# Behind two attentions: routing by scattered token numbers instead of scattered rows, on one core

## The chip, the cores and the metric

The kernel runs on one core of a Trainium2 chip. The metric is the device time in microseconds of one launch. The kernel before takes 1447.7 us, the median of three runs (1446.02 to 1453.16).

## The reference, cut to what matters

```python
x = x + xattn(layernorm(x), ctx, ctx, Wq, bq, Wk, bk, Wv, bv, Wo, bo)   # x, ctx: [16, 256, 256] f32, 16 heads of 16
h0 = layernorm(x)
# second attention: rmsnorm, qkv with 4 kv heads, rope, causal mask
r = h0 + attn(rmsnorm(h0, ln1_w)) @ wo.T
h = rmsnorm(r, ln2_w).reshape(-1, 256)            # T = 4096 tokens
logits = h @ gate_w.T                             # 8 experts
topw, topi = top_k(softmax(logits), 2); topw /= topw.sum(-1)
for e in range(8):
    out += ((silu(h @ w1[e].T) * (h @ w3[e].T)) @ w2[e].T) * wfull[:, e:e+1]   # hidden width 512
x = x + (r + out)
```

The residual of the outer sum is folded into `r` by the kernel. Each of the 4096 tokens goes to two of the eight experts, so there are 8192 choices to be computed.

## The kernel before, in words

All is float32. The program is a row of stages; each stage is one block in which every engine has its own hand-written list of instructions, and a barrier of all engines stands between two blocks.

`build` first fills constants on GpSimd, and ScalarE issues one store that fills the array `xs` with zeros (L1718). `project_and_attend` and `attend_again` are the two attentions; the second one ends by storing `r` and `h2` (the normed tokens) to DRAM in `store` (L745 to L749) and keeps the logits in SBUF. What follows is the part that the change touches.

**Weights.** A block of its own in `build` (L1725 to L1731): ScalarE issues 16 loads, all of `w13` (8 of 1 MB) and `w2` (8 of 0.5 MB), into SBUF. The next block starts when ScalarE has issued the last.

**Route** (`route`). VectorE runs a chain of small operations on [128, 32, 8] that finds each token's two experts, its place in an array sorted by expert (`rows`), each tile's expert (`expert`) and the two weights (`weight`). Experts' parts are padded to whole tiles of 128 rows, so `TILES` = 72 tiles hold all 8192 choices.

**Dispatch** (`dispatch`). SyncE loads the 32 tiles of `h2` (L1422); GpSimd scatters each twice by `rows` into `xs` (L1429), 64 indirect DMAs of 128 rows of 1 KB.

**Experts** (`experts`). For each of 72 tiles: load x from `xs` (L1476), transpose on TensorE (`turn_x`, L1559), copy by ScalarE, gate and up matmuls (`up`, L1582), Silu on ScalarE, product on VectorE (L1516), transpose (`turn_g`, L1568), copy by ScalarE, down matmuls (`down`, L1592), copy `y` on VectorE (L1509), store to `ys` by SyncE (L1481). The order on TensorE within step j is turn_g(j-1), up(j), turn_x(j+1), down(j-1). `up` and `down` each read the tile's expert number into a register first (`expert_of`, L1572). SyncE loads tile u+2 as soon as turn_x(u) is done. The middle 70 steps are a hardware loop of two steps a turn.

**Combine** (`combine`). For each of 32 tiles of tokens GpSimd gathers its two rows of `ys` by `rows` (L1649, 64 indirect DMAs), SyncE loads `r` (L1634), VectorE multiplies and adds twice (L1659, L1664), SyncE stores `out` (L1638).

Of the kernel before, what the change touches and what calls it, by code (L numbers as in the profile page):

```python
# [14 lines left out]
P = 128  # L15
# [15 lines left out]
TILES = 2 * NT + E  # L31
# [551 lines left out]
def attend_again(nc, dram, const):  # L583
# [45 lines left out]
    with ExitStack() as ctx:  # L629
# [78 lines left out]
        with nc.Block() as block:  # L708
            @block.sync
            def _(sp):  # L710
# [34 lines left out]
                def store(b):  # L745
                    sp.wait_ge(r_out, b + 1)
                    sp.dma_start(dram["r"][b].rearrange("(t p) d -> p t d", p=P), r_[b % 2][:]).then_inc(r_stored[b % 2], 16)
                    sp.wait_ge(h2_out, b + 1)
                    sp.dma_start(dram["h2"][b].rearrange("(t p) d -> p t d", p=P), h2[b % 2][:]).then_inc(h2_stored[b % 2], 16)  # L749
# [545 lines left out]
def route(nc, dram, const):  # L1295

    with ExitStack() as ctx:
# [28 lines left out]
        with nc.Block() as block:  # L1326
            @block.vector
            def _(dve):
# [61 lines left out]
                link(v.reciprocal(const["weight"][:, 0, :], den[:]))  # L1390
                link(tt(const["weight"][:, 1, :], ex[:], const["weight"][:, 0, :], ALU.mult))

            @block.scalar
            def _(act):
                act.wait_ge(diffed, 1)
                nc.scalar.activation(ex[:], diff[:], ACT.Exp).then_inc(exped, 1)
# [11 lines left out]
def dispatch(nc, dram, const):  # L1408

    RING = 4  # L1410
    with ExitStack() as ctx:
        h = [ctx.enter_context(nc.sbuf_tensor(f"p7_h{k}", [P, D], F32)) for k in range(RING)]
        sems = Sems(nc, ctx, "p7")
        h_in, sent = (sems.some(n, RING) for n in ("h_in", "sent"))
        h2 = dram["h2"].rearrange("b (t p) d -> (b t) p d", p=P)
        with nc.Block() as block:
            @block.sync
            def _(sp):
                for t in range(NT):
                    if t >= RING:  # L1420
                        sp.wait_ge(sent[t % RING], 32 * (t // RING))
                    sp.dma_start(h[t % RING][:], h2[t]).then_inc(h_in[t % RING], 16)  # L1422

            @block.gpsimd
            def _(pool):
                for t in range(NT):
                    pool.wait_ge(h_in[t % RING], 16 * (t // RING + 1))
                    for k in range(2):
                        nc.gpsimd.indirect_dma_start(  # L1429
                            dram["xs"], bass.IndirectOffsetOnAxis(ap=const["rows"][:, k, t:t + 1], axis=0), h[t % RING][:], None,  # L1430
                            bounds_check=TILES * P - 1).then_inc(sent[t % RING], 16)
                for k in range(RING):
                    pool.wait_ge(sent[k], 32 * (NT // RING))

        sems.clear()


def experts(nc, dram, const):

    LOOPS = (TILES - 2) // 2  # L1440
    with ExitStack() as ctx:
        def sb(name, shape, dt=F32):
            return ctx.enter_context(nc.sbuf_tensor(f"p8_{name}", shape, dt))
# [5 lines left out]
        x = [sb(f"x{s}", [P, D]) for s in range(2)]  # L1449
# [4 lines left out]
        y = [sb(f"y{s}", [P, D]) for s in range(2)]  # L1454
        px, pg, pu, pgT = banks.take([P, DC, P]), banks.take([P, FF]), banks.take([P, FF]), banks.take([P, FC, P])
        py = [banks.take([P, D]) for s in range(2)]
        (x_in, x_turned, xT_out, gate_done, up_done, silu_out, g_out, g_turned, gT_out, down_done, y_out, y_stored) = (
            sems.two(n) for n in ("x_in", "x_turned", "xT_out", "gate_done", "up_done", "silu_out", "g_out", "g_turned", "gT_out",
                                  "down_done", "y_out", "y_stored"))

        xs = dram["xs"].rearrange("(j p) d -> j p d", p=P)
        ys = dram["ys"].rearrange("(j p) d -> j p d", p=P)

        def steps(eng, step):

            step(0, 0)
            with eng.Fori(0, LOOPS) as i:
                for u in (1, 2):
                    step(i, u)
            step(0, TILES - 1)  # L1470

        with nc.Block() as block:
            @block.sync
            def _(sp):
                def load(i, u):
                    sp.dma_start(x[u % 2][:], xs[2 * i + u]).then_inc(x_in[u % 2], 16)  # L1476

                def store(i, u):
                    sp.wait_ge(y_out[u % 2], i + u // 2 + 1)
                    carry(sp, const)  # L1480
                    sp.dma_start(ys[2 * i + u], y[u % 2][:]).then_inc(y_stored[u % 2], 16)  # L1481

                def step(i, u):
                    if u + 2 < TILES and not (u == 2 and False):
                        sp.wait_ge(x_turned[u % 2], i + u // 2 + 1)
                        carry(sp, const)
                        load(i, u + 2)
                    if u > 0:
                        store(i, u - 1)

                load(0, 0)
                load(0, 1)
                step(0, 0)
                with sp.Fori(0, LOOPS - 1) as i:
                    for u in (1, 2):
                        step(i, u)
                for u in (TILES - 3, TILES - 2, TILES - 1):
                    step(0, u)
                store(0, TILES - 1)
                for s in range(2):  # L1500
                    sp.wait_ge(y_stored[s], 16 * TILES // 2)

            @block.vector
            def _(dve):
                def out(i, u):
                    s, n = u % 2, i + u // 2
                    dve.wait_ge(down_done[s], n + 1)
                    dve.wait_ge(y_stored[s], 16 * n)
                    nc.vector.tensor_copy(y[s][:], py[s][:]).then_inc(y_out[s], 1)  # L1509

                def step(i, u):
                    s, n = u % 2, i + u // 2
                    dve.wait_ge(up_done[s], n + 1)
                    dve.wait_ge(silu_out[s], n + 1)
                    dve.wait_ge(g_turned[s], n)
                    nc.vector.tensor_tensor(g[s][:], pu[:], sg[s][:], ALU.mult).then_inc(g_out[s], 1)  # L1516
                    if u > 0:
                        out(i, u - 1)

                steps(dve, step)  # L1520
                out(0, TILES - 1)

            @block.scalar
            def _(act):
                def gT_copy(i, u):
                    s, n = u % 2, i + u // 2
                    act.wait_ge(g_turned[s], n + 1)
                    act.wait_ge(down_done[s], n)
                    nc.scalar.copy(gT[s][:], pgT[:]).then_inc(gT_out[s], 1)  # L1529

                def xT_copy(i, u):
                    s, n = u % 2, i + u // 2
                    act.wait_ge(x_turned[s], n + 1)
                    act.wait_ge(up_done[s], n)
                    nc.scalar.copy(xT[s][:], px[:]).then_inc(xT_out[s], 1)  # L1535

                def step(i, u):
                    s, n = u % 2, i + u // 2
                    if u > 0:
                        gT_copy(i, u - 1)  # L1540
                    act.wait_ge(gate_done[s], n + 1)
                    act.wait_ge(g_out[s], n)
                    nc.scalar.activation(sg[s][:], pg[:], ACT.Silu).then_inc(silu_out[s], 1)
                    if u < TILES - 1:
                        xT_copy(i, u + 1)

                xT_copy(0, 0)
                steps(act, step)
                gT_copy(0, TILES - 1)

            @block.tensor
            def _(pe):
                def turn_x(i, u):
                    s, n = u % 2, i + u // 2
                    pe.wait_ge(x_in[s], 16 * (n + 1))
                    if u > 0:
                        pe.wait_ge(xT_out[1 - s], i + (u - 1) // 2 + 1)
                    for c in range(DC):
                        mm = nc.tensor.transpose(px[:, c, :], x[s][:, c * P:(c + 1) * P], const["ident"][:])  # L1559
                    mm.then_inc(x_turned[s], 1)  # L1560

                def turn_g(i, u):
                    s, n = u % 2, i + u // 2
                    pe.wait_ge(g_out[s], n + 1)
                    if u > 0:
                        pe.wait_ge(gT_out[1 - s], i + (u - 1) // 2 + 1)
                    for f in range(FC):
                        mm = nc.tensor.transpose(pgT[:, f, :], g[s][:, f * P:(f + 1) * P], const["ident"][:])  # L1568
                    mm.then_inc(g_turned[s], 1)

                def expert_of(i, u):
                    return pe.value_load(const["expert"][0:1, bass.ds(2 * i + u, 1)], min_val=0, max_val=E - 1)  # L1572

                def up(i, u):
                    s, n = u % 2, i + u // 2
# [194 lines left out]
```

## Time and profile before

| what | value |
|---|---|
| median of the runs | 1447.7 us |
| the profiled execution's own time | 1458.43 us |
| its span in the trace | 1456.7 us |
| granted TensorE clock, mean of the span | 0.872 of full speed |
| busy: TensorE matmul / weight load | 1106.2 us (76%) / 732.9 us (50%) |
| busy: VectorE / ScalarE / GpSimd | 663.0 us (46%) / 529.6 us (36%) / 421.3 us (29%) |
| HBM read / written | 57.72 MB / 44.04 MB |

Read from the page's 40 slices, the stages stand one behind the other: first attention to about 365 us, second attention to 795 us, weights and routing to 840 us, dispatch to 926 us, experts from 933 to 1363 us, combine to the end. Only in the attentions and the experts is TensorE busy.

### The profile page before, as it was taken

How to read it: one execution, taken by the hardware profiler on the slowest of the kernel's cores; microseconds unless marked ns; L12 is line 12 of the kernel's file. 1: busy time of each engine (PE TensorE's matmuls, PEld its weight loads, DVE VectorE, ACT ScalarE, POOL GpSimd, SP SyncE). 2: the span in 40 equal slices, each digit the busy share in tenths (PEclk: the TensorE clock that was granted, in tenths of full speed). 3: DMA queues.
4: the chain of work that ended last, by engine and by line, in shares of the span. 5: the costliest groups of instructions: out<-in, count | busy, mean ns of one | idle time of the engine just before them, and what ended most of it. 6: DMA issues, size and time to landing. Idle time of an engine off the chain costs nothing. (4 is left out here: it accounts for less than half of the span.)

```text
span 1456.7 us, 24312 instructions
## 1 busy us (share of the span) xinstructions
PE 1106.2 (76%) x7380; PEld 732.9 (50%) x7381; DVE 663.0 (46%) x2134; ACT 529.6 (36%) x1147; POOL 421.3 (29%) x735
## 2 busy tenths in 40 slices
PE   1799999997468899999996000299999999999300
PEld 1566666653345677776664000166666666666200
DVE  4688888870347788888732300011211121111233
ACT  0256666664113576666553000022222222222000
POOL 3211122100424567665443067300000000000376
PEclk9999999996578999999887555599999999999755
DMA  9998888740354566544502844211111111111366
GB/s 325 155 138 136 135 136 136 104 62 23 92 93 82 82 123 124 99 97 87 89 32 80 310 133 152 75 40 47 43 43 47 47 43 43 47 47 43 101 196 179
DMA packets 123391, 148.08 MB, mean 102 GB/s; under 512 B 16928, under 2 KB 98720, under 8 KB 123296
## 3 DMA queue, kind: packets, MB, share of 16 engines
q1 hardware_dynamic: 101520, 108.10, 37.5%
q10 hardware_dynamic: 15632, 22.02, 4.3%
q0 software_dynamic: 6144, 16.79, 3.6%
q8 instruction: 48, 0.79, 0.3%
q14 instruction: 47, 0.39, 0.1%
HBM read 57.72 MB, written 44.04 MB: 70 GB/s over the span
## 5 line engine op out<-in xcount | busy, mean ns | idle before, releaser
L1582 PE MATMUL psum<-experts_w,p_xT 128*128 x576 | 262.3, 599 | 0.9 <-ACT p_xT L1535 0.5
L1516 DVE TENSOR_TENSOR p_g<-psum,p_sg 128x512 f32<-128x512 f32 x72 | 49.8, 692 | 347.4 <-PE psum L1582 347.4
L1649 POOL DMA_INDIRECT p_y<-ys,rows x64 | 65.8, 1029 | 459.9 <-PEq L1626 440.7
L289 DVE TENSOR_REDUCE s_mx<-psum 128x2 f32<-128x512 f32 x256 | 163.3, 684 | 43.2 <-PE psum L448 42.5
L382 ACT ACTIVATE s_w<-psum 128x512 f32<-128x512 f32 x256 | 138.8, 596 | 64.8 <-PE psum L461 63.9
L1582 PEld LDWEIGHTS psum<-experts_w,p_xT 128*128 128x128 f32 x576 | 104.9, 192 | 106.5 <-issue 106.5
L1016 ACT ACTIVATE s_w<-psum 128x384 f32<-128x384 f32 x256 | 112.8, 489 | 71.3 <-PE psum L1135 70.1
L1592 PE MATMUL psum<-experts_w,p_gT 128*128 x576 | 136.3, 380 | 0.8 <-ACT p_gT L1529 0.8
L780 POOL TENSOR_SCALAR_AFFINE_SELECT s_w<-s_w 128x256 f32<-128x256 f32 x256 | 100.9, 410 | 118.6 <-ACT s_w L1016 117.2
L872 DVE CUSTOM_DVE_ANT_0 s_masked_scores<-psum,mask 128x256 f32<-128x256 f32 x256 | 107.0, 418 | 37.9 <-PE psum L1122 37.8
L1592 PEld LDWEIGHTS psum<-experts_w,p_gT 128*128 128x128 f32 x576 | 103.9, 190 | 12.6 <-issue 1.5
L1559 PE MATMUL psum<-ident,p_x 128*128 128x128 f32 x144 | 27.8, 275 | 106.8 <-DMA p_x<-xs 106.8
L1121 PE MATMUL psum<-s_ks,s_qs 48*128 48x256 f32 x256 | 85.5, 381 | 26.7 <-DMA s_ks<-s_kl 13.0
L1535 ACT COPY p_xT<-psum 128x256 f32<-128x256 f32 x72 | 27.0, 374 | 205.3 <-PE psum L1559 205.3
L1559 PEld LDWEIGHTS psum<-ident,p_x 128*128 128x128 f32 x144 | 20.5, 143 | 145.3 <-issue 145.3
L1529 ACT COPY p_gT<-psum 128x512 f32<-128x512 f32 x72 | 42.2, 586 | 129.5 <-PE psum L1568 129.5
L460 PE MATMUL psum<-s_qs,s_ks 50*128 50x256 f32 x256 | 83.3, 359 | 7.7 <-ACT s_w L382 7.4
L1134 PE MATMUL psum<-s_qs,s_ks 50*128 50x256 f32 x256 | 83.2, 374 | 3.2 <-ACT s_w L1016 3.2
L1429 POOL DMA_INDIRECT xs<-p_h,rows x64 | 62.5, 977 | 72.7 <-DMA p_h<-h 54.4
L447 PE MATMUL psum<-s_ks,s_qs 48*128 48x256 f32 x256 | 77.1, 334 | 6.7 <-DVE s_mx L289 3.6
L1211 PE MATMUL psum<-s_wo,s_aT 128*128 128x256 f32 x256 | 77.2, 454 | 5.9 <-ACT s_aT L1037 5.9
L1121 PEld LDWEIGHTS psum<-s_ks,s_qs 48*128 48x128 f32 x256 | 47.5, 193 | 64.5 <-DVE s_mx L874 28.8
(190 smaller groups left out, 2303.8 us busy)
## 6 DMA issues: line engine op xcount, KB each, us to landing
s_qs<-s_qh SPq DMA_DIRECT2D x128, 128.0 KB, 4.8
xs<-zero ACTq DMA_DIRECT2D x1, 9216.0 KB, 36.2
p_x<-xs SPq DMA_DIRECT2D x72, 128.0 KB, 2.0
ys<-p_y SPq DMA_DIRECT2D x72, 128.0 KB, 1.7
s_x<-in_x SPq DMA_DIRECT2D x32, 256.0 KB, 4.2
s_qs<-s_ql SPq DMA_DIRECT2D x64, 128.0 KB, 4.5
s_ks<-s_kh SPq DMA_DIRECT2D x64, 128.0 KB, 6.6
experts_w<-in_w ACTq DMA_DIRECT2D x8, 1024.0 KB, 14.1
```

Of the source, the lines that this page charges most:

```text
L289: nc.vector.tensor_reduce(mx[u % 2][:, :, col(h)], ps0[n % SCORES][:].rearrange("p (c k) -> p c k", k=S), AX.X, ALU.max).then_inc(score_us ...
L382: nc.scalar.activation(w[h // 4][:, h % 4, :], ps2[n % EXPS][:], ACT.Exp, scale=SCALE).then_inc(exp_done, 1)
L447: return nc.tensor.matmul(out[:, 0:S], qa[:, 0:P], ka, start=True, stop=True)
L460: return nc.tensor.matmul(out[:, 0:S], ka[:, 0:P], qa, start=True, stop=True)
L780: nc.gpsimd.affine_select(out=view, in_=view, compare_op=ALU.is_ge, fill=0.0, base=0, pattern=[[0, 2], [1, P]], channel_multiplier=-1).the ...
L872: nc.vector.tensor_tensor_reduce(masked_scores[n % SCORES][:, 0:S], ps0[n % SCORES][:, 0:S], const["mask2"][:], 1.0, -3.0e38, ALU.add, ALU ...
L1016: nc.scalar.activation(w[h // 4][:, h % 4, :], ps2[n % EXPS][:, 0:W2], ACT.Exp, scale=SCALE).then_inc(exp_done, 1)
L1121: return nc.tensor.matmul(out[:, 0:S], qa[:, P:S], ka, start=True, stop=True)
L1134: return nc.tensor.matmul(out[:, 0:S], ka[:, 0:P], qa, start=True, stop=True)
L1211: mm = nc.tensor.matmul(ps1[m % RING][:, t * D:(t + 1) * D], src[:, cc, t * P:(t + 1) * P], tile[:, cc, :], start=(cc == 0), stop=(cc == D ...
L1582: mm = nc.tensor.matmul(out[:], xT[s][:, c, :], w13[:, e, c, half * FF:(half + 1) * FF], start=(c == 0), stop=(c == DC - 1))
L1592: mm = nc.tensor.matmul(py[s][:], gT[s][:, f, :], w2[:, e, f, :], start=(f == 0), stop=(f == FC - 1))
```

## The change

`TILES` becomes 71. `r` and `h2` become arrays of 4096 + 128 rows (`acc`, `h2`). The zero fill of `xs` goes. Instead of the rows themselves, dispatch scatters 16 bytes for each choice into `slots`: token number, weight, place in `ways`. The experts stage gathers its x by token number from `h2`, multiplies y by the weight on VectorE, and scatters y by place into `ways`: choice one of every token in the first 4096 rows, choice two in the next 4096, padding rows behind. The sum of `acc` and the two parts of `ways` stands at the end of the experts stage, in 8 parts of 4 rows for each partition, loaded and stored by SyncE plainly. The weights' loads move into route's block, half of them to SyncE. The hardware loop is written out.

```diff
 # build: constants, before the first attention
-                act.wait_ge(filled, 14)
-                act.dma_start(dram["xs"]..., const["zero"]...to_broadcast([P, TILES, D])).then_inc(xs_zeroed, 16)
+                for way in range(2):
+                    g.iota(const["meta"][:, :, way, 0].bitcast(I32), pattern=[[P, NT]], base=0, channel_multiplier=1).then_inc(filled, 1)
+                    g.iota(const["meta"][:, :, way, 2].bitcast(I32), pattern=[[P, NT]], base=way * TOKENS, channel_multiplier=1).then_inc(filled, 1)
+                    g.memset(const["meta"][:, :, way, 3], 0.0).then_inc(filled, 1)
+                g.memset(const["pads"][:], 0.0).then_inc(filled, 1)
+                n += 13
+                pool.wait_ge(filled, n)
+                g.iota(const["pads"][:, :, 0]...)
+                g.iota(const["pads"][:, :, 2]...)
+                act.wait_ge(filled, 24)
+                act.dma_start(dram["slots"].rearrange("(j p) c -> j (p c)", p=P), const["pads"][0:TILES]...).then_inc(const["padded"], 16)
+                for n in ("h2", "acc"):
+                    act.dma_start(dram[n][TOKENS:TOKENS + P], const["zero"][:]).then_inc(const["padded"], 16)
 # route: the weights' block of build is gone
+            @block.sync
+            def _(sp):
+                for e in range(0, E // 2):
+                    sp.dma_start(const["w13"][:, e], ...).then_inc(const["w_experts_in"], 16)
+                    sp.dma_start(const["w2"][:, e], ...).then_inc(const["w_experts_in"], 16)
             @block.scalar
+                for e in range(E // 2, E):
+                    act.dma_start(const["w13"][:, e], ...).then_inc(const["w_experts_in"], 16)
+                    act.dma_start(const["w2"][:, e], ...).then_inc(const["w_experts_in"], 16)
                 act.wait_ge(diffed, 1)
 # dispatch: SyncE's loads of h2 are gone
+                pool.wait_ge(const["padded"], 3 * 16)
                 for t in range(NT):
-                    pool.wait_ge(h_in[t % RING], 16 * (t // RING + 1))
                     for k in range(2):
                         nc.gpsimd.indirect_dma_start(
-                            dram["xs"], ...rows[:, k, t:t + 1]..., h[t % RING][:], None, ...)
+                            dram["slots"], ...rows[:, k, t:t + 1]..., const["meta"][:, t, k, :], None, ...)
 # experts
             @block.sync
+                sp.dma_start(r[:], dram["acc"][0:TOKENS].rearrange("(p n) d -> p n d", n=NT)).then_inc(r_in, 16)
+                for j in range(TILES):
+                    if j >= METAS:                                   # METAS = 4
+                        sp.wait_ge(y_sent[j % 2], 16 * ((j - METAS) // 2 + 1))
+                    sp.dma_start(meta[j % METAS][:], slots[j]).then_inc(meta_in[j % METAS], 16)
+            @block.gpsimd
+            def _(pool):
+                def gather(j):
+                    pool.wait_ge(meta_in[j % METAS], 16 * (j // METAS + 1))
+                    if j >= XS:                                      # XS = 3
+                        pool.wait_ge(x_turned, j - XS + 1)
+                    nc.gpsimd.indirect_dma_start(x[j % XS][:], None, dram["h2"], token(j), ...).then_inc(x_in[j % XS], 16)
+                gather(0)
+                gather(1)
+                for j in range(TILES):
+                    if j + 2 < TILES:
+                        gather(j + 2)
+                    pool.wait_ge(y_out, j + 1)
+                    nc.gpsimd.indirect_dma_start(dram["ways"], place(j), y[j % 2][:], None, ...).then_inc(y_sent[j % 2], 16)
             @block.vector
-                    nc.vector.tensor_copy(y[s][:], py[s][:]).then_inc(y_out[s], 1)
+                    nc.vector.tensor_scalar(y[j % 2][:], py[j % 2][:], meta[j % METAS][:, 1:2], None, ALU.mult).then_inc(y_out, 1)
 # end of experts; combine is gone
+                for s in range(2):
+                    sp.wait_ge(y_sent[s], 16 * ((TILES - s + 1) // 2))
+                fetch(0)      # both ways' rows of part n, two loads of 512 KB; fetch(n) waits for sum n - 2
+                fetch(1)
+                for n in range(PARTS):                               # PARTS = 8
+                    sp.wait_ge(sum_done, n + 1)
+                    sp.dma_start(out[:, n * ROWS:(n + 1) * ROWS], r[:, n * ROWS:(n + 1) * ROWS]).then_inc(stored, 16)
+                    if n + 2 < PARTS:
+                        fetch(n + 2)
+                for n in range(PARTS):                               # VectorE, [128, 4, 256] each
+                    dve.wait_ge(ways_in[n % 2], 32 * (n // 2 + 1))
+                    nc.vector.tensor_tensor(first[n % 2][:], first[n % 2][:], second[n % 2][:], ALU.add).then_inc(pair_added, 1)
+                    nc.vector.tensor_tensor(r[:, at], r[:, at], first[n % 2][:], ALU.add).then_inc(sum_done, 1)
```

TensorE's order and ScalarE's work in the experts stage stay; `turn_x(j)` now waits for `x_in` of GpSimd's gather, with three buffers of x instead of two.

## Rows read from the trace of the kernel before

**Rows 1.** Windows of all engines: busy us and count, clock, DMA share, GB/s.
```profile
1080.00:1350.00 270.00, 270.00 (x1020) 166.78 (x1019) 51.77 (x93) 72.44 (x140) 0.00 (x0) 1.00 0.14 45
...
800.00:820.00 20.00, 0.00 (x0) 0.00 (x0) 0.00 (x0) 0.00 (x0) 0.00 (x0) 0.50 1.05 389
```

**Rows 2.** Timeline of one expert tile: start, us, engine, line, operation.
```profile
1339.88 1.89 PE L1592 MATMUL psum<-experts_w,p_gT 128*128 x8
...
1341.82 0.42 DVE L1509 COPY p_y<-psum 128x256 f32<-128x256 f32 x1 [1.26 <-PE psum L1592]
...
1342.05 3.60 PE L1582 MATMUL psum<-experts_w,p_xT 128*128 x8
...
1345.49 0.38 PE L1559 MATMUL psum<-ident,p_x 128*128 128x128 f32 x2
...
1345.70 1.89 PE L1592 MATMUL psum<-experts_w,p_gT 128*128 x8
```

**Rows 3.** Dispatch: timeline, then the source view of L1429 (ns min/median/max).
```profile
840.72 20.42 SPq L1422 DMA_DIRECT2D p_h<-h  x10
...
L1429 POOL DMA_INDIRECT xs<-p_h,rows x64: 969/973/1271, 843.8 to 924.5; - x64
...
DMA to landing us min/median/max: 2.4/2.4/2.7
```

**Rows 4.** Timeline of the combine stage's start.
```profile
1365.34 1.28 SPq L1634 DMA_DIRECT2D p_r<-r  x3
1366.16 1.07 POOL L1649 DMA_INDIRECT p_y<-ys,rows  x1 [440.67 <-PEq L1626]
1367.53 1.02 POOL L1649 DMA_INDIRECT p_y<-ys,rows  x1 [0.31 <-issue]
...
1370.38 0.48 DVE L1659 SCALAR_TENSOR_TENSOR p_t<-p_y,weight,p_r 128x256 f32<-128x256 f32 x1 [7.71 <-DMA p_y<-ys,rows]
```

**Rows 5.** Expert numbers: source view of L1572, then the timeline of TensorE.
```profile
L1572 PEldq TENSOR_LOAD <-expert x11: 298/303/489, 936.5 to 969.9; - x11
...
945.20 0.66 PE L1568 MATMUL psum<-ident,p_g 128*128 128x128 f32 x4 [0.57 <-DVE p_g L1516]
...
946.20 3.70 PE L1582 MATMUL psum<-experts_w,p_xT 128*128 x8 [0.34 <-issue]
```

**Rows 6.** Timeline of weights and route: first issue, first and last operation of VectorE.
```profile
796.02 0.39 ACTq L1729 DMA_DIRECT2D experts_w<-in_w  x1
...
820.10 0.09 DVE L1350 MEMSET p_ones_t<- 128x32 f32 x1 [24.95 <-PEq L1725]
...
839.70 0.19 DVE L1391 TENSOR_TENSOR weight<-p_ex,weight 128x32 f32<-128x32 f32 x1
```

**Rows 7.** Timeline of the experts stage's start.
```profile
933.33 11.92 SPq L1476 DMA_DIRECT2D p_x<-xs  x4
...
936.47 0.66 PE L1559 MATMUL psum<-ident,p_x 128*128 128x128 f32 x2 [106.85 <-DMA p_x<-xs]
```

**Rows 8.** DMA issues of the page (KB, us to landing), then timeline of two stage starts.
```profile
xs<-zero ACTq DMA_DIRECT2D x1, 9216.0 KB, 36.2
...
4.04 0.46 SPq L198 DMA_DIRECT2D s_x<-in_x  x1
...
23.32 1.41 POOL L267 COPY s_wq<-s_raw 128x128 f32<-128x128 f32 x4 [13.86 <-DMA s_bv<-in_bv]
...
366.32 0.47 SPq L753 DMA_DIRECT2D s_raw<-in_wqkv  x1
```

**Rows 9.** Windows of TensorE alone in the attentions: busy us, clock, DMA share, GB/s.
```profile
64.00:72.00 8.00, 6.52 (x39) 1.00 1.09 172
...
430.00:440.00 10.00, 7.66 (x28) 0.67 0.50 100
```

**Rows 10.** Timeline: the last y; groups by line: a VectorE operation of 576 columns.
```profile
1362.24 0.42 DVE L1509 COPY p_y<-psum 128x256 f32<-128x256 f32 x1 [2.76 <-PE psum L1592]
...
L1382 DVE TENSOR_TENSOR p_le<-p_cum,iota_j 128x576 f32<-128x576 f32 x1 | 0.8, 758 | 0.0
```

More of the change, by code:

```diff
@@ L30 @@
 NT = B * TC
-TILES = 2 * NT + E
+TOKENS = NT * P
+TILES = 2 * NT + E - 1
 BANK = 512
@@ L1454, in experts, with token, place, by_row @@
         y = [sb(f"y{s}", [P, D]) for s in range(2)]
+        ROWS = 4
+        PARTS = NT // ROWS
+        r = sb("r", [P, NT, D])
+        first = [sb(f"first{s}", [P, ROWS, D]) for s in range(2)]
+        second = [sb(f"second{s}", [P, ROWS, D]) for s in range(2)]
         px, pg, pu, pgT = banks.take([P, DC, P]), banks.take([P, FF]), banks.take([P, FF]), banks.take([P, FC, P])
         py = [banks.take([P, D]) for s in range(2)]
[L1457 to L1470, printed above, removed]
+        meta_in, x_in = sems.some("meta_in", METAS), sems.some("x_in", XS)
+        y_sent = sems.some("y_sent", 2)
+        ways_in = sems.some("ways_in", 2)
+        pair_added, sum_done, stored = (sems.one(n) for n in ("pair_added", "sum_done", "stored"))
+        (x_turned, xT_out, gate_done, up_done, silu_out, g_out, g_turned, gT_out, down_done, y_out, r_in) = (
+            sems.one(n) for n in ("x_turned", "xT_out", "gate_done", "up_done", "silu_out", "g_out", "g_turned", "gT_out",
+                                  "down_done", "y_out", "r_in"))
+        slots = dram["slots"].rearrange("(j p) c -> j p c", p=P)
+        def token(j):
+            return bass.IndirectOffsetOnAxis(ap=meta[j % METAS][:, 0:1].bitcast(U32), axis=0)
+        def place(j):
+            return bass.IndirectOffsetOnAxis(ap=meta[j % METAS][:, 2:3].bitcast(U32), axis=0)
+        def by_row(way):
+            return dram["ways"][way * TOKENS:(way + 1) * TOKENS].rearrange("(p n) d -> p n d", n=NT)
         with nc.Block() as block:
@@ L1474, in _ @@
             def _(sp):
[L1475 to L1489, printed above, removed]
@@ L1520, in _, with out @@
-                steps(dve, step)
-                out(0, TILES - 1)
+                def out(j):
+                    dve.wait_ge(down_done, j + 1)
+                    if j >= 2:
+                        dve.wait_ge(y_sent[j % 2], 16 * (j // 2))
+                    nc.vector.tensor_scalar(y[j % 2][:], py[j % 2][:], meta[j % METAS][:, 1:2], None, ALU.mult).then_inc(y_out, 1)
+                for j in range(TILES):
+                    s = j % 2
+                    dve.wait_ge(up_done, j + 1)
+                    dve.wait_ge(silu_out, j + 1)
+                    if j >= 2:
+                        dve.wait_ge(g_turned, j - 1)
+                    nc.vector.tensor_tensor(g[s][:], pu[:], sg[s][:], ALU.mult).then_inc(g_out, 1)
+                    if j:
+                        out(j - 1)
@@ L1537, in step, with gT_copy @@
[L1537 to L1549, printed above, removed]
+                def gT_copy(j):
+                    act.wait_ge(g_turned, j + 1)
+                    if j >= 2:
+                        act.wait_ge(down_done, j - 1)
+                    nc.scalar.copy(gT[j % 2][:], pgT[:]).then_inc(gT_out, 1)
@@ new lines, in xT_copy @@
+                def xT_copy(j):
+                    act.wait_ge(x_turned, j + 1)
+                    if j >= 2:
+                        act.wait_ge(up_done, j - 1)
+                    nc.scalar.copy(xT[j % 2][:], px[:]).then_inc(xT_out, 1)
+                xT_copy(0)
+                for j in range(TILES):
+                    if j:
+                        gT_copy(j - 1)
+                    act.wait_ge(gate_done, j + 1)
+                    if j >= 2:
+                        act.wait_ge(g_out, j - 1)
+                    nc.scalar.activation(sg[j % 2][:], pg[:], ACT.Silu).then_inc(silu_out, 1)
+                    if j < TILES - 1:
+                        xT_copy(j + 1)
@@ new lines, in up, with down @@
+                        mm.then_inc(done, 1)
+                def down(j):
+                    e = expert_of(j)
+                    pe.wait_ge(gT_out, j + 1)
+                    if j >= 2:
+                        pe.wait_ge(y_out, j - 1)
+                    for f in range(FC):
+                        mm = nc.tensor.matmul(py[j % 2][:], gT[j % 2][:, f, :], w2[:, e, f, :], start=(f == 0), stop=(f == FC - 1))
+                    mm.then_inc(down_done, 1)
+                pe.wait_ge(const["w_experts_in"], 16 * 2 * E)
@@ L1668, in build @@
+                turn_x(0)
+                for j in range(TILES):
+                    if j:
+                        turn_g(j - 1)
+                    up(j)
+                    if j < TILES - 1:
+                        turn_x(j + 1)
+                    if j:
+                        down(j - 1)
+                turn_g(TILES - 1)
+                down(TILES - 1)
+        sems.clear()
 def build(nc, dram):
```

225 lines of the change are left out of this document (64 added, 161 removed).

## The prediction, made before the changed kernel was run

> **What bounds the kernel now.** I read the page's 40 slices first, to cut the span into stages; then windows by stage; then the timelines at each border between stages and of one expert tile. In the windows the reader is to see two kinds of time. From 1080 to 1350 us TensorE is busy for all 270 us at full clock, GpSimd for none [rows 1]: the experts stage is bound by TensorE, one tile after the other. The timeline gives its beat: the down matmuls of one tile start at 1339.88, of the next at 1345.70, so 5.82 us a tile [rows 2]. In the other stages behind the attentions TensorE does nothing: weights and routing (796 to 840), dispatch (841 to 926), combine (1365 to the end). There one engine's issue sets the pace: ScalarE's 16 loads, then GpSimd's 64 scatters, then its 64 gathers. All these stages are in line behind a barrier, so what is cut from them is cut from the end, and the same holds for the experts.
>
> **The sum, part by part.** It is made against the profiled execution's own 1458.4 us (span 1456.7). The median of the runs is 10.7 us lower, and I carry that difference over.
>
> *Start.* The zero fill is 9.4 MB and lands 36.2 us after its issue [rows 8]. Beside it, the first attention's loads are issued from 4.04 on and its weights are complete only at 23.32 [rows 8], 19.3 us. Those ten issues take some 13 us; an issue with free DMA engines takes 0.47 [rows 8], so ten are about 5, plus about 3 us for the last 1.3 MB at 389 GB/s [rows 1] and 2 to land: 10 to 11 us instead of 19.3, a gain of 8 to 9. Against it stand nine more fills on GpSimd and two more DMA issues on ScalarE ahead of the barrier, about 3 us if each costs what its like does. Net it runs from a gain of 9 (fills free) to a loss of 3 (issues stay slow); I take a gain of 5.5, by the nearest row, the loads of the second attention, a start without a fill beside it.
>
> *Weights.* ScalarE's first issue is at 796.02, VectorE's first routing operation at 820.10 [rows 6]: 24 us in which routing waits for ScalarE to issue loads. Now routing starts with the block: gain 24. The 19.6 us of the chain (820.10 to 839.70 [rows 6]) stay; the loads, at 389 GB/s [rows 1] and 12.6 MB, are over in 32 us, far ahead of the experts. Exp stands behind eight issues of ScalarE instead of none, but is needed only at the end of the chain. Bounds: 20 to 24.
>
> *Dispatch.* SyncE's first h2 load starts at 840.72, the first scatter at 843.8, the last at 924.5: 64 scatters at a pace of 80.7/63 = 1.28 us, each 0.97 busy [rows 3]. The loads went, so the first scatter waits only for GpSimd's own start, 0.82 us behind the barrier (1365.34 to 1366.16 [rows 4]): gain 2. The scatters stay 64, with as many rows. No row shows one of 16 bytes; the bounds are 0.97 and 1.31 (the gathers' pace) a scatter, 20 us less or 2 more, and I take 1.28 as the instruction works on 128 addresses in both. The Trainium skill, DMA: Bandwidth & Descriptors, section Specifications, speaks against it: writes below 512 B are done as read and modify. By that rule each scatter would land later; nobody waits for one of them except the last, so the sum would be the same but for a microsecond or two.
>
> *Start of the experts.* Before, the x load is issued at 933.33 and TensorE starts at 936.47 [rows 7], 3.1 us. Now SyncE first issues r, 4.2 MB, and the first 2 KB of slots queue behind it. At 389 GB/s [rows 1] that is 10.8 us, then some 2 us to land, then the gather: 0.8 to start [rows 4] and 2.85 to land (1367.53 to 1370.38 [rows 4]). About 17 us, a loss of 14; 4 if the small load overtakes the large one.
>
> *The beat of the experts.* This is the term that decides. One tile goes (TILES 71): 5.8 us. But look at GpSimd's list: gather(j+2) stands behind scatter(j-1), and that waits for y_out(j-1), thus for down(j-1). On TensorE turn_x(j+2) stands in the step right behind down(j-1), and ahead of down(j). So from the end of one down to the end of the next there is a loop over GpSimd:
>
> - end of down to end of the y operation on VectorE: 1341.77 to 1342.24, 0.47 [rows 2] (the multiply in place of the copy: the same width and source);
> - release of GpSimd to the start of an indirect DMA on an idle queue: 0.82 [rows 4]; dispatch shows the same (843.8 against 840.72 plus a landing [rows 3]). I take 0.9 with the semaphore;
> - the scatter, and the gap to the next: 1.28 [rows 3];
> - gather from its start to landing: 2.85 [rows 4].
>
> That is 5.5 us. TensorE gets to turn_x at 1345.49, 3.72 us behind the end of down [rows 2]. So x is late by 1.8 us in each tile. Behind turn_x comes the register load for down, which was hidden as TensorE's sequencer ran ahead; now the sequencer stands at the wait for x. The load takes 0.30 [rows 5], with its checks behind it, and where a step began out of a wait, the next matmuls began 1.00 us behind it (945.20 to 946.20) though four transposes need 0.66 [rows 5]. I take turn_x to down as 0.9 instead of 0.21 [rows 2]. Then down, 1.89 [rows 2]. Sum: 5.55 + 0.9 + 1.89 = 8.35, say 8.4 us a tile at full clock.
>
> Bounds: with a start of 0.1 instead of 0.9 and no register load in the open it is 6.9; with the half clock in all of down it is 10.3. The clock comes in, as TensorE is now idle for over 2 us of 8.4. In the attentions 82% busy kept the full level (64 to 72), and 77% came with a mean of 0.67, so with 1.2 GHz in two thirds of the stretch (430 to 440 [rows 9]). I add 0.2 for a clock of about 0.9: 8.6 us.
>
> Before, the stage took from 936.47 to the last y at 1362.66 [rows 7, 10], 426.2 us, which is 72 x 5.82 + 7.2. Now 71 x 8.6 + 7.2 = 617.8: a loss of 191.6. Cover that is gone: the x load was two tiles ahead on an otherwise idle SyncE.
>
> *The slots' loads* (2 KB, SyncE) wait for the scatter of four tiles before, one beat earlier than the gather needs them: nothing. *Scatter of y* instead of a plain store: it is in the loop above, and its landing is waited for two tiles later: nothing.
>
> *End.* Before: 1362.66 to 1456.7, 94.0 us [rows 10]. Now: last scatter 0.9 + 2.4 to land [rows 3]; fetch(0) 1 MB, two issues of 0.47, 2.7 us at 389 GB/s, 2 to land; two additions of 1024 columns, 1.3 each (758 ns for 576 [rows 10]). The first part is summed at about 11 us. From there a buffer's turn is store and fetch issues 1.4, landing 2, 1.5 MB at 389 GB/s 3.9, and additions 2.6, about 9.3 for each two parts: the seventh part at 39, the eighth at 41.5, stored at 45.5. Gain 48.5. Bounds: 8.4 MB of loads and 4.2 MB of stores alone are 32 us, plus the same ends, 42; with no overlap of a part's load and sum, 65. So 29 to 52.
>
> Sum: -5.5 - 24 - 2 + 14 - 48.5 = -66 outside the beat, +191.6 in it: +125.6. Own time 1458.4 + 125.6 = 1584; against the runs 1573.
>
> **The rivals.**
>
> *A, forecast:* the loop over GpSimd with the clock mostly at the upper level, 8.4 to 8.6 us a tile: 1559 to 1573. For it: each term is a row. Against: the sequencer's 0.9 and the register load are read from single places.
>
> *B, the clock gives way:* at a mean of 0.67 as in 430 to 440 [rows 9] the down matmuls take 2.8 instead of 1.89, while up is still hidden beside the late x: 5.55 + 0.9 + 2.8 = 9.3 us. Stage 667.5, +241, own time 1634, so 1623. The Trainium skill, TensorE: Matmul & The Clock Gate, section A second HAM failure mode: psum-queue depth-cycling, says this of frequent short idles between groups of matmuls: the clock swings between its levels. Here 430 to 440 agrees and 64 to 72 doesn't [rows 9]. Against B: a busy stretch of 5.8 us at the upper level stays between two idles.
>
> *C, the other side:* GpSimd's loop is short enough not to matter. Place: the release of GpSimd to the landing of x; it decides at 6.83 us a tile, where the stage costs what the rest gains (426.2 + 66 = 492.2 = 71 x 6.83 + 7.2). If the beat stays 5.82, the stage is 420.4 and the time 1376. For it: no row shows a gather right behind a scatter. Against: it would need 3.72 us for what four rows put at 5.5.
>
> *D, break-even:* start lag 0.1 and no register load, 6.9 us a tile: 1453.
>
> **How the numbers follow.** A 0.62, B 0.22, C 0.11, D 0.05. The predicted time is A's 1573. The range: below it 7.5 us a tile (71 x 7.5 + 7.2 = 539.7, +113.5, thus 1495), above it B's 1623 with some 17 for the unknown of scatters and end: 1490 to 1640. No change, within 0.5% (about 7 us, what a measurement can tell), needs a beat of 6.73 to 6.93: 0.04. Faster 0.11, slower 0.85.
>
> **What would show it.** In the experts stage TensorE idle ahead of turn_x, waiting for the DMA of x, 1.5 to 2.5 us in each tile, and a beat of 8.4 to 8.6; on GpSimd pairs of scatter and gather 1.28 apart, then idle until y. Routing's first VectorE operation less than 1 us behind the attentions' end. The first x landing some 17 us behind r's issue. The end about 45 us from the last y. Wrong it is if turn_x never waits for x, or if x is late by less than 0.7 us, for then the time is below 1495.

## The result, and the profile after

The changed kernel takes 1633.42 us (median of 4 runs, 1627.44 to 1645.27) against 1450.43 before (median of 4, 1446.02 to 1454.41): a ratio of 1.127, 95% interval 1.120 to 1.135. It is 183 us slower; 1573 was forecast, in a range of 1490 to 1640. The profiled execution took 1632.49 us, span 1630.8.

First the same window of all engines for a stretch inside the experts (columns as in [rows 1]), then the timeline of a little more than one tile.

```profile
1100.00:1300.00 200.00, 159.38 (x467) 92.56 (x466) 24.69 (x42) 33.28 (x64) 44.62 (x44) 0.87 0.09 29
```

```profile
1199.40 1.90 PE L1616 MATMUL psum<-experts_w,p_gT 128*128 x4
...
1201.34 0.48 DVE L1531 TENSOR_SCALAR p_y<-psum,p_meta 128x256 f32<-128x256 f32 x1 [5.56 <-PE psum L1616]
1201.57 3.60 PE L1606 MATMUL psum<-experts_w,p_xT 128*128 x8
...
1202.63 1.03 POOL L1522 DMA_INDIRECT ways<-p_y,p_meta  x1 [7.74 <-DVE p_y L1531]
...
1203.97 1.04 POOL L1514 DMA_INDIRECT p_x<-h,p_meta  x1 [0.30 <-issue]
...
1206.86 0.44 PE L1585 MATMUL psum<-ident,p_x 128*128 128x128 f32 x2 [1.69 <-DMA p_x<-h,p_meta]
...
1207.70 3.53 PE L1616 MATMUL psum<-experts_w,p_gT 128*128 x8 [0.41 <-issue]
...
1211.28 0.48 DVE L1531 TENSOR_SCALAR p_y<-psum,p_meta 128x256 f32<-128x256 f32 x1 [5.38 <-PE psum L1616]
```

Where [rows 1] had 270 us busy of 270, TensorE is busy 159 us of 200. The loop can be followed line by line: y at 1201.34, the scatter starts 0.81 behind its end, the gather 1.34 later, x lands 2.89 after that, and only then turn_x, 5.56 us behind the end of down (1199.40 + 1.90). The idle before turn_x is marked with the DMA of x, 1.69 us. Down then takes 3.53 us where [rows 2] has 1.89: the time between two y is 9.94 us in this pair. The granted clock of the pieces of this tile (windows of TensorE: busy us, clock, DMA share, GB/s; up, then the wait for x, then down):

```profile
1201.57:1205.17 3.60, 3.60 (x10) 1.00 0.09 36
1205.17:1206.86 1.69, 0.00 (x1) 1.00 0.31 79
1207.70:1211.23 3.53, 3.53 (x9) 0.54 0.00 0
```

Over the stage, by the source view of the y operation (ns min/median/max, first and last start) and then the groups by line (busy us, mean ns of one, idle before):

```profile
L1531 DVE TENSOR_SCALAR p_y<-psum,p_meta x71: 482/484/487, 926.6 to 1582.0; 128x256 f32<-128x256 f32 x71
```

```profile
L1606 PE MATMUL psum<-experts_w,p_xT 128*128 x568 | 263.5, 607 | 0.9 <-ACT p_xT L1564 0.5
L1616 PE MATMUL psum<-experts_w,p_gT 128*128 x568 | 211.7, 538 | 29.5 <-issue 28.8
L1522 POOL DMA_INDIRECT ways<-p_y,p_meta x71 | 73.2, 1032 | 506.8 <-DVE p_y L1531 490.3
...
L1585 PE MATMUL psum<-ident,p_x 128*128 128x128 f32 x142 | 31.5, 304 | 221.8 <-DMA p_x<-h,p_meta 221.8
```

The beat is (1582.0 - 926.6)/70 = 9.36 us. Up costs what it did (599 ns a matmul before, 607 now), down went from 380 to 538 ns: the lower of the clock's two levels (1.2 GHz of 2.4) falls mostly on down, behind the wait, and hardly on up. The idle in front of turn_x is 221.8 - 118.25 = 103.5 us without the stage's first wait, 1.48 a tile, and that in front of down 28.8/70 = 0.41: 1.9 us of idle a tile in the mean, 2.1 in the tile shown.

The borders between the stages, on the timeline:

```profile
24.83 1.09 PE L527 MATMUL psum<-ident,s_xn 128*128 128x128 f32 x4 [24.83 <-POOL s_xn L279]
...
784.16 0.09 DVE L1351 MEMSET p_ones_t<- 128x32 f32 x1 [0.94 <-PEq L60]
...
803.75 0.22 DVE L1392 TENSOR_TENSOR meta<-p_ex,meta 128x32 f32<-128x32 f32 x1
805.67 1.26 POOL L1430 DMA_INDIRECT slots<-meta,rows  x1 [27.31 <-PEq L1424]
...
894.51 0.34 SPq L1484 DMA_DIRECT2D p_r<-acc  x1
894.89 4.03 SPq L1488 DMA_DIRECT2D p_meta<-slots  x4
909.03 1.06 POOL L1514 DMA_INDIRECT p_x<-h,p_meta  x1 [21.72 <-DMA p_meta<-slots]
...
911.94 0.66 PE L1585 MATMUL psum<-ident,p_x 128*128 128x128 f32 x2 [118.25 <-DMA p_x<-h,p_meta]
...
1582.00 0.48 DVE L1531 TENSOR_SCALAR p_y<-psum,p_meta 128x256 f32<-128x256 f32 x1 [2.70 <-PE psum L1616]
```

From these two profiles the difference of the spans, 174.1 us, adds up so:

| stretch | before | after | difference | forecast |
|---|---|---|---|---|
| start to the end of the attentions' work | 795.1 | 783.2 | -11.9 | -5.5 |
| from there to the end of routing | 44.8 | 20.8 | -24.0 | -24 |
| to SyncE's first issue for the experts | 93.4 | 90.5 | -2.9 | -2 |
| to TensorE's first transpose there | 3.1 | 17.4 | +14.3 | +14 |
| to the last y | 426.2 | 670.5 | +244.3 | +191.6 |
| to the end of the span | 94.0 | 48.3 | -45.7 | -48.5 |

One row is far off: the experts, by 53 us. The start is off by 6.4 the other way, the rest by less than 3.

### The profile page after: what moved, and what is told of

Read it like the earlier page. It is cut to its first block and busy times, and to the rows that moved or that the text cites. A ratio compares the mean times of both kernels' runs of the same rounds, so it can differ in the third digit from the quotient of the medians.

```text
span 1630.8 us, 23136 instructions
## 1 busy us (share of the span) xinstructions
PE 1209.7 (74%) x7358; PEld 782.4 (48%) x7358; DVE 654.6 (40%) x2084; ACT 527.8 (32%) x1144; POOL 503.5 (31%) x822
## 5 line engine op out<-in xcount | busy, mean ns | idle before, releaser
L1616 PE MATMUL psum<-experts_w,p_gT 128*128 x568 | 211.7, 538 | 29.5 <-issue 28.8
L1522 POOL DMA_INDIRECT ways<-p_y,p_meta x71 | 73.2, 1032 | 506.8 <-DVE p_y L1531 490.3
L1585 PE MATMUL psum<-ident,p_x 128*128 128x128 f32 x142 | 31.5, 304 | 221.8 <-DMA p_x<-h,p_meta 221.8
L290 DVE TENSOR_REDUCE s_mx<-psum 128x2 f32<-128x512 f32 x256 | 163.4, 685 | 45.7 <-PE psum L449 45.0
L1616 PEld LDWEIGHTS psum<-experts_w,p_gT 128*128 128x128 f32 x568 | 143.1, 263 | 72.7 <-issue 46.2
L1531 DVE TENSOR_SCALAR p_y<-psum,p_meta 128x256 f32<-128x256 f32 x71 | 34.4, 484 | 326.3 <-PE psum L1616 326.3
L1606 PEld LDWEIGHTS psum<-experts_w,p_xT 128*128 128x128 f32 x568 | 108.2, 202 | 107.4 <-issue 107.4
L1585 PEld LDWEIGHTS psum<-ident,p_x 128*128 128x128 f32 x142 | 14.6, 143 | 279.8 <-DMA p_x<-h,p_meta 159.8
L1514 POOL DMA_INDIRECT p_x<-h,p_meta x71 | 73.8, 1039 | 43.1 <-DMA p_meta<-slots 21.7
```

The source lines that it names most:

```text
L290: nc.vector.tensor_reduce(mx[u % 2][:, :, col(h)], ps0[n % SCORES][:].rearrange("p (c k) -> p c k", k=S), AX.X, ALU.max).then_inc(score_us ...
L1522: nc.gpsimd.indirect_dma_start(dram["ways"], place(j), y[j % 2][:], None, bounds_check=2 * TOKENS + TILES * P - 1).then_inc(y_sent[j % 2], 16)
L1585: mm = nc.tensor.transpose(px[:, c, :], x[j % XS][:, c * P:(c + 1) * P], const["ident"][:])
L1606: mm = nc.tensor.matmul(out[:], xT[j % 2][:, c, :], w13[:, e, c, half * FF:(half + 1) * FF], start=(c == 0), stop=(c == DC - 1))
L1616: mm = nc.tensor.matmul(py[j % 2][:], gT[j % 2][:, f, :], w2[:, e, f, :], start=(f == 0), stop=(f == FC - 1))
```

## Experiments

The theory: the loop over y, scatter and gather sets the beat, 8.35 us at the upper clock level, and the rest of the 9.36 us is the clock that falls because TensorE waits. The rivals: GpSimd or the DMA engines are simply too slow for two indirect DMAs a tile; or something else than the clock makes down slow.

**Gathers one tile further ahead.**

```diff
-    METAS, XS = 4, 3
+    METAS, XS = 6, 3
                 gather(1)
+                gather(2)
                 for j in range(TILES):
-                    if j + 2 < TILES:
-                        gather(j + 2)
+                    if j + 3 < TILES:
+                        gather(j + 3)
                     pool.wait_ge(y_out, j + 1)
```

> The changed kernel with its gathers issued one tile further ahead (gather j+3 ahead of the scatter of tile j, six slot buffers instead of four), all work the same. Theory (the loop from down over the y operation, scatter and gather to turn_x sets the beat): the gather gets 5.8 us more and turn_x waits for nothing, the beat of the experts goes from 9.36 to 5.82 us, TensorE's clock stays at its upper level, 250 us less, about 1383. Rival (GpSimd's indirect DMAs, two of 1.34 us a tile, or their landing hold the beat by themselves): 1600 or more.

Measured: 1386.15 us (1376.9 to 1391.66), ratio to before 0.952 (0.945 to 0.958); a second time 1391.05 (1385.78 to 1394.78), 0.957 (0.953 to 0.961). The window of all engines, same stretch:

```profile
1100.00:1300.00 200.00, 200.00 (x757) 123.85 (x756) 40.61 (x69) 53.61 (x104) 71.51 (x69) 1.00 0.16 47
```

TensorE is busy 200 us of 200 at full clock, with GpSimd busy for more, not less, than in the changed kernel (71.5 against 44.6 us). The beat is (1339.2 - 934.6)/70 = 5.78 us. So GpSimd and the DMA engines have room for two indirect DMAs a tile; where the gather stands in GpSimd's list, together with two more buffers for slots, is worth 242 to 247 us. This version is faster than both kernels.

**The same with the four slot buffers.** Only the second part of the edit above (`gather(j + 3)`), `METAS` stays 4.

> As the first kernel (gathers one tile further ahead) but with the four slot buffers of the changed kernel. The slots' load for tile j+3 then waits for the landing of the scatter of tile j-1. Theory: a loop over two tiles of y operation 0.5, scatter's start 0.8, its landing 2.4, slots' load 0.3 + 2.4, gather's start 0.8, its landing 2.9, turn_x to down 0.8 and down 1.9, 12.8 us for two tiles, 6.4 us each: about 1424. Rival (the slots' load is early enough, as the prediction had it): 1383 as the first.

Measured: 1421.89 us (2 runs, 1419.47 and 1424.31), so the order alone is worth 211.5 us against the changed kernel; beat (1375.5 - 934.9)/70 = 6.29 us, by the source view of the y operation. The timeline:

```profile
1203.87 1.04 POOL L1514 DMA_INDIRECT p_x<-h,p_meta  x1 [3.75 <-DMA p_meta<-slots]
1205.21 1.03 POOL L1523 DMA_INDIRECT ways<-p_y,p_meta  x1 [0.31 <-issue]
```

GpSimd now waits 3.75 us ahead of this gather for the slots' load, and 268.5 us in 64 tiles of the stage. A loop over a scatter's landing and a slots' load, hidden so far, became the bound: (6.29 - 5.78) x 71 = 36 us, as the two times say (1421.89 - 1386.15).

**Work put into the wait.** Two float32 matmuls into an unused bank:

```diff
                     up(j)
                     if j < TILES - 1:
+                        for k in range(2):
+                            nc.tensor.matmul(idle[:], const["ident"][:], w13[:, 0, k, 0:FF], start=True, stop=True)
                         turn_x(j + 1)
```

> The changed kernel with two more float32 matmuls of 512 columns (about 1.7 us at the upper clock) into an unused bank just ahead of turn_x, where TensorE waits 1.8 us for x; their result is used by nobody. Theory (the loop costs 8.3 us at the upper clock, and the rest of the 9.36 us is the clock that falls because TensorE is idle there): the clock stays up, down takes 1.89 us again, the beat is 8.3 to 8.4, so 1555 to 1565, faster with more work. Rival (the extra microsecond comes from the DMA or the issue, not the clock): the beat stays 9.36 or grows by up to 1.7, 1633 to 1750.

> The changed kernel with one filler matmul (0.86 us at the upper clock) instead of two, so that about 1 us of each wait for x stays idle. Theory (the loop is 8.35 us, and the clock falls only where enough idle stands together): either the clock stays up and the time is that of two fillers, 1571, or it falls in some windows and lies between 1571 and 1633. Rival (any idle wait brings the clock down as without filler): 1633.

Measured: with two fillers 1571.56 us (2 runs, 1571.27 and 1571.84), with one 1568.42 (1562.78 and 1574.07). More work, 62 and 65 us less time than the changed kernel. The experts stage itself, from the first transpose to the last y, takes 602.0 and 601.5 us in these profiles where the changed kernel took 670.5, so 69 less; the whole profiles differ by less (61 and 58), as the changed kernel's had come to routing 8 and 11 us earlier. The groups by line of TensorE with two fillers, and then the timeline with one:

```profile
L1607 PE MATMUL psum<-experts_w,p_xT 128*128 x568 | 258.5, 598 | 0.7 <-ACT p_xT L1565 0.5
L1617 PE MATMUL psum<-experts_w,p_gT 128*128 x568 | 141.0, 391 | 29.6 <-issue 28.8 <-ACT p_gT L1559 0.8
L1628 PE MATMUL psum<-experts_w,ident 128*128 128x512 f32 x280 | 131.6, 592 | 0.0
```

```profile
1201.87 1.02 PE L1628 MATMUL psum<-experts_w,ident 128*128 128x512 f32 x2
1203.70 0.44 PE L1586 MATMUL psum<-ident,p_x 128*128 128x128 f32 x2 [0.81 <-DMA p_x<-h,p_meta]
1204.56 1.99 PE L1617 MATMUL psum<-experts_w,p_gT 128*128 x8 [0.42 <-issue]
```

Down is back at 391 ns a matmul and 1.99 us in all, and the beat is (1521.3 - 937.3)/70 = 8.34 us with two fillers and (1523.0 - 937.7)/70 = 8.36 with one, where TensorE still waits for x: what the loop's terms give. With one filler 0.81 and 0.42 us of the tile shown are idle, 1.26 a tile in the mean of 1100 to 1300 us, and the granted clock there is 1.00 all the same (0.87 in the changed kernel). So the microsecond between 8.36 and 9.36 is the clock's; 1.3 us of idle a tile went with the full level here, 1.9 us didn't.

**The register load.** Two fillers, and down keeps up's register:

```diff
                 def up(j):
-                    e = expert_of(j)
+                    e = held[j] = expert_of(j)
                 def down(j):
-                    e = expert_of(j)
+                    e = held.pop(j)
```

> As the filler kernel, and down uses the register that up loaded with the same tile's expert number, so no register load stands behind turn_x. Theory (the 0.84 us from turn_x to down holds 0.6 us of register load that the late x puts in the open): beat 7.7, about 1515. Rival (the 0.84 us is the transposes and the start of the matmuls): no change against the filler kernel, 1555 to 1565.

Measured: 1521.72 us (1519.13 and 1524.31), beat (1473.3 - 932.5)/70 = 7.73. The same group of down, and the timeline of turn_x and down:

```profile
L1619 PE MATMUL psum<-experts_w,p_gT 128*128 x568 | 137.0, 384 | 0.8 <-ACT p_gT L1559 0.8
```

```profile
1202.25 0.44 PE L1586 MATMUL psum<-ident,p_x 128*128 128x128 f32 x2
1202.52 1.92 PE L1619 MATMUL psum<-experts_w,p_gT 128*128 x8
```

The idle of 28.8 us marked "issue" ahead of down is gone, and down starts 0.27 us behind turn_x instead of 0.84. In the kernel before, the same load stood there and turn_x to down took 0.21 [rows 2]: it cost nothing that can be seen while TensorE's sequencer ran ahead, and 0.6 us a tile where the sequencer had stood at a wait. TensorE is busy for 199.9 of 200 us now (1100 to 1300), fillers included, so in this kernel its own list is as long as the loop; without fillers the gain of the kept register was not measured.

**The place of r's load.** On the kernel with gathers further ahead, SyncE's 4.2 MB load moves from the head of its list to behind six loads of slots, then to behind twelve:

```diff
-                sp.dma_start(r[:], ...).then_inc(r_in, 16)
                 for j in range(TILES):
+                    if j == METAS:            # 6; the other kernel: j == 2 * METAS
+                        sp.dma_start(r[:], ...).then_inc(r_in, 16)
```

> The kernel with gathers further ahead, and SyncE's load of r (4.2 MB) issued behind the first six loads of slots instead of ahead of them. Theory (the first slots' load waits in SyncE's queue for the 4.2 MB ahead of it): the first x lands 10 to 11 us earlier, and the gathers behind it run beside the r load with little harm, 10 us less than the base. Rival (small load and large load share the DMA engines, so the order in the queue is nothing, and the wait is the landing of the scatters): no change.

> The kernel with gathers further ahead, and the load of r issued behind the first twelve loads of slots, that is some tiles into the experts stage, where the DMA engines are mostly idle. Theory (behind six slots' loads the first gather still shared the DMA engines with r and took 8.9 us to land instead of 2.9): the first x lands 5.5 us behind the stage's first issue, 11 us earlier than with r first, and the beat takes no harm: about 11 us below the kernel with r first (1391 in this form), 1376 to 1381. Rival (r's 4.2 MB stall a gather in the middle as much as at the start): no better than behind six, 1382.

Measured: behind six 1382.04 us (1380.67 to 1391.84; r first, on the same chip, 1391.05); behind twelve, on another chip, 1380.39 (1374.18 to 1383.29), ratio to before 0.947 (0.942 to 0.953), the lowest median here, though not clear of the one behind six. The run-to-run spread is as wide as the effect, so the start of the stage is read from the profiles. r first, behind six, behind twelve, each on the timeline:

```profile
903.17 0.34 SPq L1484 DMA_DIRECT2D p_r<-acc  x1
...
916.70 1.06 POOL L1514 DMA_INDIRECT p_x<-h,p_meta  x1 [20.86 <-DMA p_meta<-slots]
...
919.67 0.66 PE L1586 MATMUL psum<-ident,p_x 128*128 128x128 f32 x2 [117.45 <-DMA p_x<-h,p_meta]
```

```profile
902.61 2.91 SPq L1489 DMA_DIRECT2D p_meta<-slots  x6
905.02 1.07 POOL L1515 DMA_INDIRECT p_x<-h,p_meta  x1 [9.75 <-DMA p_meta<-slots]
...
913.93 0.66 PE L1587 MATMUL psum<-ident,p_x 128*128 128x128 f32 x2 [112.28 <-DMA p_x<-h,p_meta]
```

```profile
902.30 37.58 SPq L1489 DMA_DIRECT2D p_meta<-slots  x9
906.61 1.07 POOL L1515 DMA_INDIRECT p_x<-h,p_meta  x1 [11.65 <-DMA p_meta<-slots]
...
909.62 0.66 PE L1587 MATMUL psum<-ident,p_x 128*128 128x128 f32 x2 [108.31 <-DMA p_x<-h,p_meta]
```

TensorE starts 16.5, 11.3 and 7.3 us behind the stage's first issue. Behind six, half of the gain was given back: the gather went out at 905.02 and took 8.9 us to land, beside r, instead of 2.9. My 10 to 11 us for the first x were too much: it was 5.2. The time fell by 9.0 all the same, so some 4 us of it are of another origin or chance. The expected 5.5 us behind twelve were too few by 1.8: the first gather started 4.3 us after the stage's first issue, 2.4 behind six; why it was later here stays open.

**One part of the change alone, on the kernel before:** the weights' loads in route's block, half on SyncE.

> The kernel before with only one part of the change: the weights' loads stand in route's block, half on SyncE and half on ScalarE. Theory (24 us of ScalarE's issue stood ahead of routing and are now beside it): 24 us less, about 1429. Rival (the loads' traffic now meets the h2 loads and scatters of dispatch, or Exp is late behind the issues): 5 to 15 us less only.

Measured: 1442.17 us (1440.35 to 1442.36), ratio 0.992 (0.989 to 0.994): 12 us less than before on the same chip (1454.22), half of the 24. (The wait for the zero fill moved into route too, ahead of Exp.) Its timeline:

```profile
792.33 0.09 DVE L1350 MEMSET p_ones_t<- 128x32 f32 x1 [0.95 <-PEq L59]
...
811.93 0.19 DVE L1391 TENSOR_TENSOR weight<-p_ex,weight 128x32 f32<-128x32 f32 x1
...
813.30 35.78 SPq L1432 DMA_DIRECT2D p_h<-h  x11
829.29 1.27 POOL L1439 DMA_INDIRECT xs<-p_h,rows  x1 [42.76 <-DMA p_h<-h]
```

Routing is done early, but the first h2 load stands in SyncE's queue behind the weights: 16.0 us from its issue to the first scatter, 3.1 in [rows 3]. Of the rival's two mechanisms it is the first; Exp runs at 807.18 and is waited for by nobody. So two parts of the change only pay in full together: the 24 us come because dispatch no longer loads anything.

**The zero fill.** Put back in two places on the kernel with gathers further ahead: ahead of the stores of h2's and acc's padding, and behind them.

```diff
+                act.dma_start(dram["unread"]..., const["zero"]...to_broadcast([P, 72, D])).then_inc(const["unread"], 16)
                 for n in ("h2", "acc"):
                     act.dma_start(dram[n][TOKENS:TOKENS + P], ...)
```

In both, ScalarE also waits for the fill in route, ahead of Exp.

> The kernel with gathers further ahead, and the store of 9.4 MB of zeros of the kernel before put back at the start (into an array that nobody reads). Theory (the fill slowed the first attention's loads and their issue, and the lost time stays till the end of the attentions): 5 us more at TensorE's first matmul, and 5 to 12 us more in all, the attentions' end again near 790 to 795. Rival (the first attention absorbs a late start, and the 12 us between the two kernels at the attentions' end are chance of the clock's windows): no change or 5 at most.

> As the kernel with the zero fill back, but the fill is ScalarE's last issue at the start, so that no other issue stands behind its 9.4 MB. Theory (a fill beside the first attention costs TensorE's first matmul 5 us, and the attentions give it back, as the other runs' attention ends at 792 with and without it suggest): first matmul near 30 us, the attentions' end at 791 to 795, the time 0 to 4 us above the kernel without fill (1386 to 1391). Rival (the 5 us stay): attentions' end near 797, 5 us or more above.

Measured: ahead 1413.42 us (1404.44 to 1419.17), behind 1396.7 (1394.82 to 1402.71), without 1386.15 and 1391.05. The first tested something else than it was meant to, and says nothing on either side's case: the next store of ScalarE took 28.1 us to issue, and the barrier held everybody.

```profile
5.92 28.10 ACTq L1704 DMA_DIRECT2D h<-zero  x1
```

The second says that the fill costs 6 to 11 us in all (against 1391.05 and 1386.15, measured on other chips, so no more than roughly); TensorE starts at 35.77 instead of 24.8, 11 us late, and routing at 799.87 instead of 792.7, 7 late. Against the theory, the attentions don't give it all back. They may give back some: with the fill as it was before, TensorE starts at 29.75 and routing at 792.33 (the kernel with the weights in route), no later than in most profiles without a fill. One profile each doesn't settle it.

## Why the prediction was right, and where it was off

*Direction and mechanism:* the loop over GpSimd came out as worked out. End of down to the end of the y operation 0.52 (forecast 0.47), start lag 0.81 (0.9), scatter 1.34 (1.28), gather to landing 2.89 (2.85): 5.56 against 5.55. Turn_x to down 0.84 (0.9). Two edits confirm the structure: the gathers further ahead, with six slot buffers, take the whole loss away, and the kept register takes away 0.6 us of the 8.34.

*The step that failed is the clock's term.* I added 0.2 us to the 8.4 for a clock of about 0.9; it was 1.0 (9.36 - 8.36, the beat with one filler). That is 71 x (9.36 - 8.6) = 54 us, the error of the experts' row. The 60 between 1573 and 1633 add up so: 52.7 from the experts, -6.4 from the start, 2.2 from the other rows of the table, and 11.6 from the executions: the profile before was 10.7 us above its median, and I carried that over, but the profile after is 0.9 below the median of its runs. The range held the result because its upper end was drawn from rival B; with 1640 as its end, the margin is under 7 us and smaller than the spread of the four runs. Rival B, 9.3 us and 1623, was the case that came: its down of 2.8 us was measured as 211.7/71 = 2.98, though its mean clock of 0.67 was not. What I argued against B, that a long busy stretch stands between two idles, didn't hold the level: the mean clock was 0.87 from 1100 to 1300 us, and the low stretches hit down (0.54 in the tile shown), the part that nothing covers. A mean of the clock is no measure of its price here; that depended on which instructions the low level met. The Trainium skill, TensorE: Matmul & The Clock Gate, section A second HAM failure mode: psum-queue depth-cycling, has the level swing where TensorE idles briefly again and again. With 1.9 us of idle a tile the trace agrees, with 1.3 us (one filler) it doesn't.

*Weights:* 24.0 measured, but the reason was incomplete. I counted it as the end of a wait and gave dispatch a gain of 2 of its own; the single edit shows that without the new dispatch half would have been lost to SyncE's queue. The Trainium skill, DMA: Bandwidth & Descriptors, section Queues, rings and completion order, says that each DMA engine takes the descriptors of one ring in order; the 16.0 us of the h2 load agree.

*Dispatch:* the 16-byte scatters have the old pace, (886.3 - 805.7)/63 = 1.28 us. They land after 2.3 us in the median, 2.4 in [rows 3], but that median mixes two cases: the eight that start before 815 us, beside the weights' loads (DMA share 1.06 there), took 6.0 to 7.4 us, those from 820 us on 2.1 in the median. The pace stayed 1.28 in both, as nobody waits for a landing but the last. The Trainium skill, DMA: Bandwidth & Descriptors, section Specifications, says that the DMA engines read and modify for transfers below 512 B. A later landing by that rule doesn't show here: 2.1 us against 2.4 for rows of 1 KB. The measurement decides.

*Start of the experts:* 17.4 against 17, and the reason held: with the small loads issued first, the first gather starts 2.4 us behind the stage's first issue instead of 13.5. *End:* 48.3 against 45.5.

*Start:* the first matmul came 4.9 us earlier, 5.5 was forecast, and the table has 11.9 at the end of the attentions. Both terms of the 5.5 came: the first load is issued 2.7 us later (6.75 against 4.04), and the weights are complete 11.6 us behind it instead of 19.3. The extra is chance of the one execution: eight other profiles with the same front reach routing at 787.9 to 795.0 (five of them at 792.1 to 793.0), this one at 784.2. Whether any of the 4.9 us arrives is not shown: with the old front, the kernel before would be at about 796, the one with the weights in route is at 792.33. The granted clock differs between executions of one front: 0.98 from 30 to 100 us and 0.99 from 100 to 350 in this profile, 0.80 to 0.98 and 0.94 to 0.98 in the eight others. That it makes the difference is not shown either, for the kernel with r behind six also has 0.98 in the first stretch and comes to routing at 792.1.

*The slots' loads:* "nothing" held in the changed kernel, with the loop 9.36 long, and no longer held once the loop was cured (36 us with four buffers).

## What to carry to other kernels

When a prefetch moves to another engine, write down that engine's list and look for what stands ahead of the prefetch: a prefetch queued behind a consumer's output is no prefetch. Then close the loop and add its terms; here four rows gave it to 0.1 us. When a load moves to another queue, look at what the next stage issues there: here that took half of the gain.

## What the runs showed of the hardware that I had not expected

- Where TensorE idled for 1.9 us in a beat of 9.36, its clock was 0.87 in the mean and the low level cost 1.0 us a tile; with 1.0 or 1.9 us of matmuls for nobody put into the wait it was 1.00, and the kernel 62 to 65 us faster.
- An indirect DMA on GpSimd costs the same for rows of 16 bytes and of 1 KB: 0.97 us busy, 1.28 from one to the next. They landed after 2.1 us (16 bytes, once the weights' loads were through) and 2.4 (1 KB); beside the weights' loads the 16-byte ones took 6.0 to 7.4, at the same pace of issue.
- A register load on TensorE showed no cost while its sequencer ran ahead (0.21 us from turn_x to down), and 0.6 us behind a wait (0.84 to 0.27 with the register kept).
- ScalarE's issue of a 128 KB store behind a 9.4 MB one took 28.1 us, where ahead of it the same store took 0.37.
- The same front part of the program reached routing at 784.2 to 795.0 us in nine profiles; a gain of a few us in the attentions can't be read from one pair of profiles.
